# Seven block products for W1 and w_fc in a bf16 transformer layer: block sums on VectorE, weight preparation moved between stages

**Profile.** One profiled execution on the slowest core, in us unless ns is written; L12 is line 12 of the kernel. 1 busy time (PEld: TensorE's weight loads), 2 busy tenths in 40 slices (PEclk: granted clock), 3 DMA queues, 4 the chain that ended last, 5 costly groups with the idle time before them and its releaser, 6 DMA issues.

```text
span 3164.7 us, 39840 instructions; the slowest of 8 cores (3120.4 to 3164.7 us)
## 1 busy us (share of the span) xinstructions
PE 3057.5 (97%) x14599; PEld 1433.8 (45%) x14882; DVE 1203.7 (38%) x1798; ACT 704.9 (22%) x1060; POOL 175.1 (6%) x244
## 2 busy tenths in 40 slices
PE   5999989988899999999999999999999999999998
PEld 2454544444454444444444444444444444444443
DVE  5555455577766444421162121106212200631311
ACT  4333245532255211110041011003101100320310
POOL 0000000011100000100010000001000000100000
PEclk9999998899999999999999999999999999999999
DMA  7655376687777886543253332335333333432322
GB/s 201 173 153 160 110 190 138 154 182 175 210 242 237 220 238 177 156 129 120 94 144 104 115 117 100 116 100 142 109 110 123 101 104 113 136 113 89 109 89 83
DMA packets 252878, 449.21 MB, mean 142 GB/s; under 512 B 124288, under 2 KB 140800, under 8 KB 252688
## 3 DMA queue, kind: packets, MB, share of 16 engines
q1 hardware_dynamic: 237600, 396.17, 44.0%
q0 software_dynamic: 14592, 50.34, 5.1%
q10 hardware_dynamic: 496, 0.15, 0.0%
HBM read 353.78 MB, written 76.55 MB: 136 GB/s over the span
## 4 chain that ended last, share of the span: by engine, by line
PE 88%; DMA 5%; DVE 3%; issue 2%; ACT 1%; SPq 1%; another core or an unknown queue 0%; POOL 0%; DVEq 0%; ACTq 0%; POOLq 0%
PE ps L715 20%; PE ps L571 15%; PE ps L722 14%; PE ps L762 7%; PE ps L761 7%; PE ps L760 7%; PE ps L766 7%; PE ps L765 6%; DMA R<-w 2%; DMA R<-wpj 1%; PE ps L580 1%; PE ps L725 1%; PE ps L660 1%; PE ps L834 0%; PE ps L835 0%
## 5 line engine op out<-in xcount | busy, mean ns | idle before, releaser
L715 PE MATMUL ps<-T,R 128*128 128x512 bf16 x3005 | 668.4, 380 | 4.9 <-ACT R L998 1.2
L571 PE MATMUL ps<-H,T 128*128 128x512 bf16 x2162 | 477.2, 381 | 3.1 <-issue 0.4
L715 PEld LDWEIGHTS ps<-T,R 128*128 128x128 bf16 x3072 | 299.7, 98 | 356.7 <-issue 5.4
L722 PE MATMUL ps<-T,R 128*128 128x512 bf16 x2007 | 455.4, 379 | 2.3
L760 PE MATMUL ps<-R,H 128*128 128x512 bf16 x999 | 378.6, 379 | 3.4 <-ACT R L998 1.7
L762 PE MATMUL ps<-R,H 128*128 128x512 bf16 x1004 | 380.5, 379 | 1.2
L761 PE MATMUL ps<-R,H 128*128 128x512 bf16 x1001 | 379.4, 379 | 1.4 <-issue 0.2
L766 PE MATMUL ps<-R,H 128*128 128x512 bf16 x952 | 360.8, 379 | 2.1 <-issue 0.5
L765 PE MATMUL ps<-R,H 128*128 128x512 bf16 x927 | 351.3, 379 | 0.4
L571 PEld LDWEIGHTS ps<-H,T 128*128 128x128 bf16 x2208 | 216.2, 98 | 256.5 <-issue 5.1
L1416 DVE CAST H<-R 128x512 bf16<-128x512 f32 x256 | 109.3, 427 | 528.8 <-ACT R L1013 344.8
(11 more groups left out here) (141 smaller groups left out, 2258.9 us busy)
## 6 DMA issues: line engine op xcount, KB each, us to landing
R<-w1s SPq DMA_DIRECT2D x128, 512.0 KB, 3.6
R<-w2s SPq DMA_DIRECT2D x128, 512.0 KB, 3.3
R<-fcs SPq DMA_DIRECT2D x128, 288.0 KB, 2.8
R<-pjs SPq DMA_DIRECT2D x64, 512.0 KB, 3.3
R<-x SPq DMA_DIRECT2D x32, 512.0 KB, 6.1
R<-w1t SPq DMA_DIRECT2D x32, 512.0 KB, 6.0
w1s<-R SPq DMA_DIRECT2D x32, 512.0 KB, 4.5
R<-w SPq DMA_DIRECT2D x32, 512.0 KB, 5.8
```

The source lines that it names most:

```text
L571: ins = t.matmul(bank(b), T4[:, l, k, ts], wslab(w, k)[:, cols], start=(pi == 0 and k == 0), stop=(pi == 2 and k == ND - 1))
L715: ins = t.matmul(bank(b), slot[:, o:o + 128], T4[:, l, c, gcols], start=(pi == 0 and c == 0), stop=(pi == 2 and c == ND - 1))
L722: t.matmul(bank(b), slot[:, c * 128:(c + 1) * 128], T4[:, l, c, gcols], start=(l == 0 and c == 0), stop=False)
```

**Timings so far.**

| what | before |
|---|---|
| median of 3 runs | 3144.42 us (3131.21 to 3156.34) |
| the profiled execution: own time, span | 3166.2 us, 3164.7 us |
| PE (TensorE matmul) busy | 3057.5 us, 97% |
| DVE (VectorE) busy | 1203.7 us, 38% |
| ACT (ScalarE) busy | 704.9 us, 22% |
| share of PE in the chain of work that ended last | 88% (DVE 3%, DMA 5%) |
| DMA | 449.21 MB, mean 142 GB/s |

**Computes.**

```python
# attention block: q, k, v projections, elu features, linear attention, Wo, layer norm
h   = gelu(attn_out @ W1 + b1)                       # 1024 -> 4096
out = layernorm(h @ W2 + b2 + attn_out, g2, be2)     # 4096 -> 1024
# second block, weights rounded to -1, 0, 1 per output row and scaled by the mean of |w|
scale = clip(mean(abs(w)), 1e-5); tern = clip(round(w / scale), -1, 1)
h = x @ (tern_fc * scale_fc).T + gate * (x @ v.T @ fast_b.T @ u.T)
y = square(relu(h)) @ (tern_proj * scale_proj).T
```

**Patch.** W1 and FC now work in pairs of feature blocks. The two blocks of 128 output features, the two halves of the 1024 inputs and the two halves of 256 tokens make a 2 by 2 by 2 block product, done with seven products in place of eight: the weights are stored as seven blocks (three of them, A11, A12 and a negated A22, and four sums S1 to S4), and three sums of token blocks T2, T3 and T4 are made on VectorE (`combine`) ahead of each stage. Matmuls have 256 columns in place of 512. The results are put together by ScalarE (`parts_1_5`, `part_7`) and VectorE (`add_parts`) into the two buffers `TMP`, then ScalarE's function and VectorE's split follow. W1's blocks are made in V/K (W1 is 7 blocks of 256 KB per pair in place of 8), two slabs of W2 per tile are split in Q, and the absolute sums of w_proj are taken in O. Of w_fc, 13 slabs are made in stage 0, 10 in stage 1 and 9 in stage 2; w_proj goes to the two stages of W2 of group 1.

```diff
+FC_STEPS = ([(0, i) for i in range(6, 32, 2)] + [(1, i) for i in (0, 1, 3, 4, 6, 7, 9, 10, 12, 13)]
+            + [(2, i) for i in (0, 1, 2, 4, 5, 7, 8, 10, 12)])
...
 # TensorE
-                            for pi, (wl, l) in enumerate(((0, 0), (0, 1), (1, 0))):
-                                for c in range(ND):
-                                    o = wl * 1024 + c * 128
-                                    ins = t.matmul(bank(b), slot[:, o:o + 128],
-                                                   T4[:, l, c, gcols],
...
+            def block_product(k, dst, name, weights, start=False):
+                for w, l in weights:
+                    for c in range(4):
+                        ins = t.matmul(dst, w[:, c * 128:(c + 1) * 128],
+                                       token_block(k, name, l, c), start=start, stop=False,
+                                       skip_group_check=True)
+                        start = False
+                return ins
...
+            def main_half(k, i):
+                if i % 2 == 0:
+                    if m >= 2:
+                        t.wait_ge(sum_ok, 2 * (M - 2) + 2)
...
+                        block_product(k, X, "B11", of_fc(s0, 0), start=True)
...
+                        block_product(k, Y, "T1", of_fc(s0, 2)).then_inc(pe_part, 1)
+                        block_product(k, Z, "T3", of_fc(s0, 1), start=True)
...
+                        block_product(k, W, "B21", of_fc(slot(1), 0)).then_inc(pe_part, 1)
...
+                    t.wait_ge(part_ok, 2 * M + 1)
...
+                    block_product(k, X, "T2", of_fc(s1, 1))
+                    block_product(k, Y, "B22", of_fc(s1, 2))
+                    t.wait_ge(part_ok, 2 * M + 2)
...
+                    block_product(k, Z, "T4", of_fc(s1, 3)).then_inc(pe_step, 1)
 # ScalarE
+            def parts_1_5(k, m):
+                if M:
+                    a.wait_ge(sum_ok, 2 * M)
+                a.copy(PT15, bank(4 * (k % 2) + 2 * (m % 2))).then_inc(part_ok, 1)
+            def part_7(k, m):
...
+                a.copy(PT7, bank(4 * (k % 2) + 2 * (m % 2) + 1)[:, 256:512]).then_inc(part_ok, 1)
+            def function(k, i):
+                w = MAIN0[k] + (i ^ 1)
+                a.wait_ge(sum_ok, w + 1)
+                buf = TMP[i % 2]
+                if STAGES[k][0] == "W1":
+                    a.activation(buf, buf, AF.Gelu, bias=b1c[:, i:i + 1]).then_inc(tmp_ok, 1)
+                else:
+                    st.after(a.activation(buf, buf, AF.Relu, scale=scn_fc[:, i:i + 1]))
+                    a.activation(buf, buf, AF.Square).then_inc(tmp_ok, 1)
...
+                            parts_1_5(k, m)
+                            if m:
+                                function(k, 2 * m - 1)
+                            part_7(k, m)
+                            if m:
+                                function(k, 2 * m - 2)
...
+                    if fc_slab(k, i) is not None:
+                        fc_scale(fc_slab(k, i))
 # VectorE
+            def combine(k, p, tmp):       # one of 16 parts of a stage: 4 or 5 steps of 128x256
...
+            def add_parts(k, m):
+                if M:
+                    v.wait_ge(hp, 2 * M)
+                v.wait_ge(part_ok, 2 * M + 2)
+                st.after(v.tensor_tensor(PT7, PT7, PT5, ALU.add))
+                v.wait_ge(pe_step, n + (3 if kind == "W1" else 2))
+                st.after(v.tensor_copy(PT5, X))
+                v.tensor_tensor(CB[:, 256:512], PT7, PT5, ALU.add)
+                v.tensor_tensor(CA[:, 256:512], Y, PT5, ALU.add)
...
+                v.tensor_tensor(CB[:, 0:256], Z, PT5, ALU.add).then_inc(sum_ok, 1)
+                v.tensor_tensor(CA[:, 0:256], W, PT1, ALU.add).then_inc(sum_ok, 1)
+            def split_h(k, i):
+                w = MAIN0[k] + (i ^ 1)
+                v.wait_ge(tmp_ok, w + 1)
+                st.after(v.tensor_copy(h_pair(i, 0), TMP[i % 2]))
+                v.tensor_tensor(h_pair(i, 1), TMP[i % 2], h_pair(i, 0), ALU.subtract
+                                ).then_inc(hp, 1)
...
+                    if fc_slab(k, i) is not None:
+                        fc_ternary(fc_slab(k, i))
+                    m = fc_slab(k, i, 2)
+                    if m is not None and m % 2:
+                        fc_sums(m // 2)
...
                         ln_step(k, i)
...
                     if kind in ("W1", "FC"):
+                        if i % 2 == 0 and i:
+                            split_h(k, i - 1)
+                            split_h(k, i - 2)
+                        if i % 2:
+                            add_parts(k, i // 2)
 # preparation of W1 in V/K, per tile: seven blocks of 128x512 and four sums
+                for j in range(3):
+                    block_lo(s, j)
+                block_sums(s)
...
+                        for jb in range(3, NB):
+                            block_lo(s, jb)
 # O: token sums of stage 0, from tile 6 on
+                    for p in (range(2 * (s - 6), 2 * (s - 5)) if s < 12 else (s,)):
+                        combine(0, p, SCROW)
```

More of the change, by code:

```diff
@@ L21 @@
 NR = 4
[L25 to L48, removed]
+BLOCKS = ["A11", "A12", "N22", "S1", "S3", "S2", "S4"]
+PLACE = {"A11": 0, "S1": 1, "S3": 2, "A12": 3, "S2": 4, "S4": 5, "N22": 6}
+NB = len(BLOCKS)
+STEPS = {"W1": NF, "FC": NF, "W2": 16, "PJ": 8}
+SLOTS = {"W1": 2 * NF, "FC": NF, "W2": 16, "PJ": 8}
 STAGES = []
@@ L75, with fc_slab, pj_slab, fc_bank @@
 YEV_STAGE = {stage_of("PJ", g, 1) + 1: g for g in range(G)}
+FC_STEPS = ([(0, i) for i in range(6, 32, 2)] + [(1, i) for i in (0, 1, 3, 4, 6, 7, 9, 10, 12, 13)]
+            + [(2, i) for i in (0, 1, 2, 4, 5, 7, 8, 10, 12)])
+FC_BEFORE = [sum(1 for st in FC_STEPS if st[0] < k) for k in range(4)]
+FC_AT = {STEP0[k] + i: m for m, (k, i) in enumerate(FC_STEPS)}
+def fc_slab(k, i, later=0):
+    return FC_AT.get(STEP0[k] + i - later)
+PJ_STAGE = stage_of("W2", 1, 0)
+def pj_slab(k, i):
+    return 16 * (k - PJ_STAGE) + i if k in (PJ_STAGE, PJ_STAGE + 1) else None
+def fc_bank(m):
+    return (6, 2, 4)[FC_STEPS[m][0]] + m % 2
+def pj_bank(m):
+    return (6 if m < 16 else 2) + m % 2
+def comb_parts(k, i):
+    if k + 1 >= len(STAGES) or STAGES[k + 1][0] not in ("W1", "FC"):
+        return []
+    steps = (7, 9, 11, 13) if STAGES[k][0] == "W2" else (3, 4, 5, 6)
+    return [4 * steps.index(i) + n for n in range(4)] if i in steps else []
+def pair0(k):
+    return MAIN0[k] // 2
+def fc_pairs(k, m):
+    return m + NF // 2 * sum(1 for st in STAGES[:k] if st[0] == "FC")
+def comb_group(k):
+    return None if k == 0 else 1 if STAGES[k][:2] == ("FC", 0) else 0
 def t2_slot(kind):
-    return 6 if kind == "W2" else 3
+    return 5 if kind == "W2" else 2
 class Steps:
@@ L188, in build_program @@
         WST = [R(8192), R(9216)]
+        WST2 = [R(8192), R(15360)]
         WOUT = [Rb(10240), Rb(11264)]
+        BOUT = [Rb(10240 + 512 * j, 512) for j in range(3)]
+        WQST = R(11776, 512)
+        WB = dict(A11=WST[0][:, 0:512], A12=WST[0][:, 512:1024], A21=WST[1][:, 0:512],
+                  N22=WST[1][:, 512:1024], S1=WST[1][:, 512:1024], S3=WST[1][:, 0:512],
+                  S2=WST[0][:, 0:512], S4=WST[0][:, 512:1024])
         XS, Kb, Vb, Eb, BK, BV = R(12288), R(14336), R(15360), R(16384), R(17408), R(18432)
@@ L280, in wait_z1, with wait_all_blocks @@
             wait_tile(eng, NT + 4 * g + 3)
[L282 to L287, removed]
+        def wait_all_blocks(eng):
+            for b in range(3):
+                eng.wait_ge(b_out[b], 16 * len(range(b, NB * NT, 3)))
         def wait_all_slabs(eng):
             for b in range(2):
-                eng.wait_ge(wo_out[b], 16 * (NF // 2) + 32 * (NF // 2))
+                eng.wait_ge(wo_out[b], 32 * (NF // 2))
         PIECES = []
@@ L330, in next_slab, with load_pair @@
[L330 to L340, removed]
+            def load_pair(s):
+                for e in range(2):
+                    sy.dma_start(out=WST[e], in_=w1t_d[2 * s + e].rearrange("p k f -> p (k f)")
+                                 ).then_inc(w1_in[e], 16)
@@ new lines, in store_blocks, with load_wq @@
+            def store_blocks(s, j0, j1):
+                for j in range(j0, j1):
+                    n = NB * s + j
+                    sy.wait_ge(b_split, n + 1)
+                    sy.dma_start(out=w1s_d[s, :, PLACE[BLOCKS[j]]], in_=BOUT[n % 3]
+                                 ).then_inc(b_out[n % 3], 16)
+            def load_wq(s):
+                if s:
+                    sy.wait_ge(wq_split, s)
+                sy.dma_start(out=WQST, in_=wq_d[(s // 2) * 128:(s // 2 + 1) * 128,
+                                                (s % 2) * 512:(s % 2 + 1) * 512]
+                             ).then_inc(wq_in, 16)
@@ new lines, in load_w2, with store_w2 @@
+            def load_w2(n):
+                sy.dma_start(out=WST2[n % 2], in_=w2_d[n * 128:(n + 1) * 128, :]
+                             ).then_inc(ws_in[n % 2], 16)
+            def store_w2(n):
```

(176 more changed lines are left out.)

590 lines of the change are left out of this document (322 added, 268 removed).

**Outcome.** The edit cost 10.1% of the run time.

The changed kernel is 10% slower: the ratio to the kernel before is 1.101 (95% interval 1.095 to 1.106). Its fast runs take 3463 and 3471 us; the other three fell in a state in which one die runs at a lower clock, and the ratio leaves them out. The profiled execution took 3470.6 us with a span of 3469.0 us, against 3166.2 and 3164.7 us.

A forecast was written before the change was run, and what follows sets the result against it. TensorE was taken to bound W1 and FC before, and a serial VectorE and ScalarE loop to bound FC after. The terms 3144 - 63 + 57 + 10 + 10 + 5 gave about 3163 us; predicted 3160, range 3090 to 3210 us.

The forecast's parts named there:

- no change to 1%: Whole kernel: time within 1% of the kernel before, chance 0.40; faster by over 1% 0.24, slower by over 1% 0.36.
- the term for V/K: V/K and DMA together: perhaps 5 us more.
- The matmul rate: TensorE in W1 and FC: matmuls of 256 columns run at their full rate of 109 ns, shorter ones cost nothing extra.
- The loop of FC: FC: serial VectorE and ScalarE loop of 7.8 us a pair against TensorE's 6.5 us, so FC is bound by it.
- FC's term: FC, all stages: some 57 us more; about 124 us a stage, 135 us with a layer norm, against 118.
- Forecast 63 us in three groups: Three W1 stages: loop of 6.5 us stays under TensorE's 9.2 us, so they keep a gain of 63 us.
- a loop of 12.5 us a pair: Stage 0: abs sums and ternary step stand inside the loop, about 12.5 us a pair, so it loses about 10 us.
- 30 us of token sums on VectorE: O: token sums add some 30 us of VectorE work to tiles it already paces, perhaps 10 us more.
- the forecast's other terms: W1 in three stages -63 us, FC +57, stage 0 +10, O +10.

**Why the prediction was wrong.**

It forecast 3160 us with a range of 3090 to 3210, no change to 1% as the likeliest case. The kernel took 3463 to 3471 us, 10% more than before. The step that failed is the term for V/K, the stage that prepares the seven W1 blocks: the forecast gave V/K and DMA 5 us together, and V/K ended at 576.5 us in place of 401.7 on the slowest core, 175 us more. The second is a missing term: the two W2 stages of group 0, to which most of w_fc's preparation moved, took 83.5 us more and had no term at all.

- **V/K was priced at almost nothing.** The 5 us were set without a row, a wait or an order of queues. Making seven blocks and four sums of each pair of W1 slabs put one serial loop through the tile: load of the pair, blocks, sums, the seventh block, which needs an output buffer whose store is issued late, the K eviction (VectorE's addition that takes K out of PSUM) queued behind it, the elu chain that normalizes K, the product of K and V on TensorE. The tile went from 22.5 to 34.9 us, and of the 175 us of V/K 141 are TensorE's idle time and 34 its longer busy time at a lower granted clock (0.84 in place of 0.98). Shown: with the seventh block moved behind the elu chain, work unchanged, V/K got 89 us shorter and the kernel took 3376 us in place of 3469. With the store of the fourth block issued earlier instead, V/K got 75 us shorter. With both, and w_fc's buffers doubled, leaving the later loads of W1 out took 34 us more from V/K. Some 49 us over the time before remain then: 35 of idle time and 14 of busy time, at a granted clock of 0.95. That they come from the added VectorE and ScalarE work inside the loop is argued, not shown: VectorE is busy for 16.4 us of a tile there, 11.8 before, and no run isolates it.
- **The stages W2 of group 0 were left out.** 19 of the 32 slabs of w_fc were moved there, w_proj was moved out, and the forecast had no term for either; the two stages lost 83.5 us, 72 of them as idle time of TensorE. A slab pair is assembled in a single pair of buffers whose store waits behind a ring load, which waits for TensorE's step. With a second pair of buffers the stages took 214.1 us in place of 268.7, so that is 55 of the 83.5 us. Issuing the next slab's load earlier as well gave 9 us at most; the rest is open.
- **The stages W2 of group 1 were left out too**: +31.7 us, since w_proj is now made there. 18 us of it are busy time of TensorE (it now transposes w_proj in these stages; before, it did so in those of group 0) and 13 idle time. The trace shows VectorE waiting 57.9 us for loads of w_proj and ScalarE 31.2 us for its stores; no run tested what these waits cost.
- **The matmul rate was right.** The prediction held that 256 columns with a weight load each run in 109 ns; 1152 of them took 125.92 us, 109.3 ns each. The Trainium skill, TensorE: Matmul & The Clock Gate, section "Wait — 56ns, not 53.3ns?", gives N / 2.4 GHz plus about 2.5 ns from start to start, which for 256 columns is an estimate of 109.2 ns; the trace agrees.
- **The loop of FC was right.** The prediction said that the additions, copies, functions and the split of a pair form a loop of 7.8 us in FC, above TensorE's 6.5 us, so FC would get 57 us slower instead of 56 faster, at 124 us for a plain stage and 135 us with a layer norm. Read from the trace (no run changed this loop), the loop took 7.7 us, the plain stage 125.4 us, two of the others 133.6 and 134.5 us, and FC got 69.8 us slower in all. The third took 147.2 us; there an eviction of the stage before waits 16.4 us for a store of w_proj, which is about the 13 us by which FC's term was too small.
- **W1 gained less.** Forecast 63 us in three groups, measured 44.8. Group 1, with the layer norm beside it, gained 17.6, the others 12.3 and 14.9. TensorE alone would need 16 x 84 x 0.1093 = 147 us for a stage, 19 under the 165.8 of before and not 21, since 256 columns take 109.3 ns and half of 512 took 107.9 (165.8 us over 768 matmuls). The stages took 150.8 to 157.1 us; in group 2 the chain has a wait of 6.6 us for the first W1 blocks.
- **Stage 0 and O.** Stage 0 was to lose 10 us by a loop of 12.5 us a pair, but 16 pairs of 12.5 us are 200 us, 4 over the 196.2 of before. It took 225.2 us, and 216.5 to 223.5 us on the cores of the two runs that change the order in V/K alone; what the loss is made of was not tested. O was to lose 10 us by 30 us of token sums on VectorE; VectorE's busy time in O rose by 5 us only (157.1 to 161.7), as other preparation left it, and O took 191.2 to 193.1 us on the eight cores, against 192.8 to 195.2 us on cores 2 to 5 before: neither a loss nor a gain to speak of.
- **Q had no term and needed none.** Its 31.8 us of gain on the slowest core are an accident of the profiled execution of the kernel before, in which four cores, the slowest among them, had a granted clock of 0.86 in Q (235.5 to 237.2 us) and the other four 0.98 to 0.99 (205.3 to 210.5 us); the changed kernel takes 204.1 to 207.9 us on all eight.

With the forecast's other terms as they stand (-63, +57, +10, +10) and the measured losses of V/K and of the W2 stages of groups 0 and 1 (174.8, 83.5 and 31.7 us), the sum from 3144 us is 3448 us: the error is in the preparation of the weights, outside the block product itself.

**What to carry to other kernels.**

Preparation work that is "hidden" beside a bound engine has to be priced by the order of the in-order queues it enters: write down, for one tile, which instruction waits for which buffer, and what critical work (here the K eviction) is queued behind that wait. Every single staging or output buffer added to such a queue can close a loop through a DMA's round trip, of 6 to 10 us here, and a store issued by a queue that also waits for the bound engine is late by a step of that engine. Taking one wait out of such a loop uncovers the next, so the gains of two repairs in one loop need not add: 89 and 75 us alone, 91 us together.

Where a stage differs between two traces for no reason in the code, look at the other cores of the same execution first: here four cores had the stage Q at one clock and four at another.

**What the hardware showed.**

- The queue that issues transfers is as much an in-order queue as an engine's: the store of a finished block left 6.6 us late behind another transfer's wait. The Trainium skill, DMA: Bandwidth & Descriptors, section "Anatomy of one DMA — SWDGE (gpsimd) path", says that DMA engines do not wait on semaphores and that any wait happens on the issuing sequencer before dispatch. The trace agrees, for transfers that SyncE issues: the block sums end at 1233.2, the ring load ahead of their store goes out at 1238.89, the store at 1239.77.
- TensorE's granted clock in Q was 0.86 before and 0.98 after on the slowest cores, and the change has no part in it (core: us, PE, PEld, DVE, ACT, POOL busy, clock, DMA share, GB/s). First the kernel before on its core 6, then after on core 7, then the kernel before again, in the same execution as the first row, on core 3:

```profile
402.00:639.00 237.00, 225.07 (x1025) 104.71 (x1041) 135.14 (x156) 128.78 (x238) 0.00 (x0) 0.86 0.69 161
```

```profile
577.00:782.00 205.00, 198.89 (x1041) 95.98 (x1039) 149.28 (x169) 103.38 (x135) 0.00 (x0) 0.98 0.64 191
```

```profile
402.00:606.00 204.00, 195.74 (x1034) 96.20 (x1033) 134.53 (x156) 127.48 (x239) 0.00 (x0) 0.99 0.63 188
```

  TensorE was 95% busy in Q on core 6, and the 48 long matmuls of a Q tile took 12.51 us there, where the same 48 take 10.52 us on core 3 and in the changed kernel. Cores 0, 1, 6 and 7 had a clock of 0.86 in Q and cores 2 to 5 one of 0.98 to 0.99, in one execution of one kernel. In the run that loads W1 for the first tile only it was the other four: cores 2 to 5 had 0.81 in V/K and 0.81 to 0.86 in Q, cores 0, 1, 6 and 7 0.95 to 0.96 and 0.95 to 0.97. So the low clock came to four cores at a time, two of each die, and to different ones. What lowered the clock was not found; as a mean over the stage, 0.86 lies between the two levels of 1.2 and 2.4 GHz.
